# Pool's prologue in cross-attention: a one-column subtraction first, the rows of ones behind the first pair's low keys

**Trace summary.** How to read it: one execution, slowest core, us unless ns; L and a number is a source line. 1 busy time by engine, 2 the same in 40 slices (tenths; PEclk the granted TensorE clock), 3 DMA queues, 4 the chain that set the end, 5 groups by cost and what they waited for, 6 DMA issues and landing times. The chain is left out here.

```text
span 1364.8 us, 21431 instructions
## 1 busy us (share of the span) xinstructions
PE 1267.0 (93%) x8447; PEld 1007.4 (74%) x8447; DVE 867.7 (64%) x1135; ACT 882.1 (65%) x1546; POOL 409.9 (30%) x369
## 2 busy tenths in 40 slices
PE   6999999999999999899999999999999979888663
PEld 5988787878787878697878787888788734667422
DVE  5557676676657677646676657665757645657366
ACT  6768686777777776766777777686858412535242
POOL 5406152433434251322433424251606022030000
PEclk8999999999999999999999999999999979897886
DMA  4000000000000012200000000000000064252000
GB/s 173 2 1 20 1 20 1 20 12 9 20 1 16 1 36 62 67 1 1 20 17 5 20 1 20 1 20 1 16 1 4 1 203 63 34 69 33 1 0 16
DMA packets 29683, 34.62 MB, mean 25 GB/s; under 512 B 3984, under 2 KB 26000, under 8 KB 29328
## 3 DMA queue, kind: packets, MB, share of 16 engines
q1 hardware_dynamic: 27536, 29.83, 8.3%
q0 software_dynamic: 2048, 3.43, 1.8%
HBM read 25.89 MB, written 0.52 MB: 19 GB/s over the span
## 5 line engine op out<-in xcount | busy, mean ns | idle before, releaser
L536 DVE TENSOR_TENSOR prob_sum<-prob_sum,probs 128x1024 f32<-128x1024 f32 x224 | 261.7, 1221 | 170.6 <-ACT probs L437 169.9
L348 POOL TENSOR_TENSOR k_split<-probs,k_split 64x512 fp32r<-64x512 f32 x128 | 164.5, 1286 | 354.4 <-ACT probs L399 352.9
L513 DVE TENSOR_REDUCE step_max<-scores_a 128x2 f32<-128x1024 f32 x128 | 156.6, 1224 | 93.4 <-PE scores_a L639 93.3
L350 POOL TENSOR_TENSOR k_split<-probs,k_split 64x512 fp32r<-64x512 f32 x128 | 164.6, 1286 | 9.6
L437 ACT ACTIVATE probs<-scores_a 128x1024 f32<-128x1024 f32 x98 | 100.5, 1026 | 93.2 <-PE scores_a L652 93.2
L513 DVE TENSOR_REDUCE step_max<-scores_b 128x2 f32<-128x1024 f32 x128 | 155.7, 1216 | 0.1
L437 ACT ACTIVATE probs<-scores_b 128x1024 f32<-128x1024 f32 x98 | 100.5, 1026 | 55.5 <-PE scores_b L652 55.5
L340 POOL TENSOR_TENSOR w_lo<-w_raw,w_hi 128x768 fp32r<-128x768 f32 x16 | 38.5, 2405 | 305.4 <-ACT w_hi L366 298.3
L663 PE MATMUL out_ps<-probs,v_far 128*64 128x256 f32 x1024 | 118.0, 382 | 0.0
L663 PE MATMUL out_ps<-probs,v_near 128*64 128x256 f32 x1024 | 118.0, 382 | 0.0
L651 PE MATMUL scores_a<-q_twice,k_split 128*128 128x256 f32 x392 | 100.4, 289 | 0.2 <-ACT probs L437 0.2
(11 more groups left out here) (227 smaller groups left out, 2873.4 us busy)
## 6 DMA issues: line engine op xcount, KB each, us to landing
ctx_rows<-in_ctx_dram SPq DMA_DIRECT2D x10, 512.0 KB, 3.9
w_raw<-in_L_xattn_w_v_dram SPq DMA_DIRECT2D x14, 256.0 KB, 3.1
probs<-in_ctx_dram SPq DMA_DIRECT2D x6, 512.0 KB, 6.0
grouped<-dots_sb SPq DMA_DIRECT2D x16, 136.0 KB
grouped<-dots_sb POOLq DMA_DIRECT2D x16, 136.0 KB, 13.1
w_raw<-in_L_xattn_w_q_dram SPq DMA_DIRECT2D x16, 128.0 KB, 2.3
w_raw<-in_L_xattn_w_k_dram SPq DMA_DIRECT2D x16, 128.0 KB, 2.5
wo_pair<-in_L_xattn_w_o_dram SPq DMA_DIRECT2D x16, 128.0 KB, 2.0
```

Source lines behind the costliest of these rows:

```text
L348: pool.tensor_tensor(k_split[DH:P, A, keys], staged[0:DH], k_split[0:DH, A, keys].bitcast(F32), ALU.subtract).then_inc(k_low, 1)
L350: pool.tensor_tensor(k_split[0:DH, B, keys], staged[DH:P], k_split[DH:P, B, keys].bitcast(F32), ALU.subtract).then_inc(k_low, 1)
L513: dve.tensor_reduce(step_max[:, :, 1 - h, j - 1], scores[h][:, :, :], X, ALU.max).then_inc(max_done, 1)
L536: dve.tensor_tensor(prob_sum[:, h, :], prob_sum[:, h, :], probs[:, j % 2, h, :], ALU.add).then_inc(sum_done, 1)
```

**Timings so far.**

- median of 3 runs: 1367.49 us (1366.55 to 1367.82)
- the profiled execution: its own time, span in the trace: 1366.61 us, 1364.8 us
- busy: TensorE, ScalarE, VectorE, Pool: 93%, 65%, 64%, 30% of the span
- mean granted clock of TensorE: 0.967
- Pool's three memsets of `k_ones`, start and duration: 3.33 + 3.51, 8.97 + 3.51, 12.54 + 3.50 us
- end of ScalarE's first `w_hi`: 15.59 us
- DMA traffic of the context loads falls to zero: about 16.4 us
- first projection of the queries on TensorE: 21.53 to 22.70 us

**Reference program.**

```python
x = x + cross_attention(layernorm(x), ctx)      # the change acts here
x = x + self_attention(layernorm(x))
x = x + gated_ffn(x)

def cross_attention(q_in, ctx):                 # x: 2x256x256, ctx: 2x4096x256, 16 heads of 64
    q, k, v = q_in @ w_q, ctx @ w_k, ctx @ w_v
    attn = softmax(q @ k.T * 64 ** -0.5)        # per head, 256 x 4096
    return (attn @ v) @ w_o
```

**Patch.** Pool first subtracts one column of `ones` from another into a new tile `warm_pool`, which nothing reads. It then waits for the normalised rows and clears the half of `k_ones[:, A]`, no longer waiting for the identity. The first pair's `w_lo` comes directly behind that. The two fills with ones run after the first pair's sixteen subtractions of low keys, and TensorE waits for one more count at the same place as before.

```diff
@@ -140,6 +140,7 @@
         recip = prob_sum[:, A, 2 * SEQ:3 * SEQ]
         outT = r.sbuf("outT", [P, SEQ])
         ones = r.sbuf("ones", [P, DH])
+        warm_pool = r.sbuf("warm_pool", [P, 1])
         ramp = r.sbuf("ramp", [P, 2, BLOCK32])
 
         scores = [r.psum("scores_a", [P, 2, CHUNK]), r.psum("scores_b", [P, 2, CHUNK])]
@@ -325,14 +326,11 @@
             pool.memset(ones[:, :], 1.0).then_inc(consts_ready, 1)
             pool.memset(neg_max[:, :, :], 0.0).then_inc(consts_ready, 1)
             pool.wait_ge(consts_ready, 2)
-            pool.wait_ge(ident_made, IDENT)
-            pool.memset(k_ones[DH:P, A, :].bitcast(F32), 0.0).then_inc(consts_ready, 1)
+            pool.tensor_tensor(warm_pool[:, :], ones[:, 0:1], ones[:, 1:2], ALU.subtract).then_inc(consts_ready, 1)
             pool.wait_ge(consts_ready, 3)
             pool.wait_ge(norm_chain, NORMALISED)
-            pool.memset(k_ones[DH:DH + 1, A, :].bitcast(F32), 1.0).then_inc(consts_ready, 1)
+            pool.memset(k_ones[DH:P, A, :].bitcast(F32), 0.0).then_inc(consts_ready, 1)
             pool.wait_ge(consts_ready, 4)
-            pool.wait_ge(cleared_b, 1)
-            pool.memset(k_ones[0:1, B, :].bitcast(F32), 1.0).then_inc(consts_ready, 1)
 
             def body(it, b, i, parity):
 
@@ -350,13 +348,18 @@
                     pool.tensor_tensor(k_split[0:DH, B, keys], staged[DH:P], k_split[DH:P, B, keys].bitcast(F32),
                                        ALU.subtract).then_inc(k_low, 1)
                 pool.wait_ge(k_low, 2 * STEPS * (it + 1))
-            pool.wait_ge(consts_ready, 5)
+                if is_first(it):
+                    pool.memset(k_ones[DH:DH + 1, A, :].bitcast(F32), 1.0).then_inc(consts_ready, 1)
+                    pool.wait_ge(cleared_b, 1)
+                    pool.wait_ge(consts_ready, 5)
+                    pool.memset(k_ones[0:1, B, :].bitcast(F32), 1.0).then_inc(consts_ready, 1)
+                    pool.wait_ge(consts_ready, 6)
             for b in range(BATCH):
                 pairs_of_batch(pool, b, body)
 
             pool.affine_select(out=ramp[:, 0, :], in_=ramp[:, 0, :], compare_op=ALU.is_ge, fill=0.0, base=0,
                                pattern=[[1, BLOCK32]], channel_multiplier=-1).then_inc(consts_ready, 1)
-            pool.wait_ge(consts_ready, 6)
+            pool.wait_ge(consts_ready, 7)
 
         @block.scalar
         def _(act):
@@ -714,7 +717,7 @@
                 project_v(it, b, i, parity, STEPS - 2)
 
                 if is_first(it):
-                    pe.wait_ge(consts_ready, 5)
+                    pe.wait_ge(consts_ready, 6)
                 pe.wait_ge(max_chain, 2 * it + 2)
                 for qt in range(QT):
                     last = pe.transpose(k_ps[0][:, qt * P:(qt + 1) * P], neg_max[:, qt, :], ident[:, :])
```

**After the run.** New time over old: 0.9961, so close to no change.

| | before | changed |
|---|---|---|
| median of 7 runs each | 1367.82 us (1366.38 to 1368.32) | 1362.92 us (1359.6 to 1363.8) |
| ratio, 95% interval | | 0.9961 (0.9951 to 0.9971) |
| profiled execution, span | 1366.61, 1364.8 us | 1362.96, 1361.1 us |
| mean granted clock of TensorE | 0.967 | 0.969 |

A forecast was written before the change was run, and what follows sets the result against it. TensorE was busy 93% of the span and the heads' steady work a chain, so a prologue gain stays. One term, ScalarE's earlier start on the keys: 1367.49 - 3.4 = 1364.1 us, 8 times in 10 within 1362.2 to 1366.6.

The forecast's parts named there:

- The path: Prologue into the heads' chain: what comes earlier stays earlier, with Pool and ScalarE pacing the next steps in the same form.
- one term: ScalarE's start on the first keys: at 24.37 us instead of 27.77, 3.4 us gained; 2.4 if the clock still fell.
- Both halves of the term: TensorE before the first keys: no gap at 22.70 us, and six matmuls at full clock, 1.4 us instead of 2.54.
- The step that failed: Pool's first low weights: the one-column subtraction takes over their 7.10 us wait, so they run from 15.7 to 17.5 us.
- the prediction's second case: Pool's 7.10 us wait belongs to the program's place: only the memsets' 0.4 us won, 1367.1 us; within 0.2% had 0.32.
- The wait moved to 1.2 us: Pool's one-column subtraction at about 1.2 us takes the 7.10 us cost in the loads' shadow; the clear then runs 8.9 to 12.4.
- The fear that the cost could be worked off only once the traffic ends: Pool's prologue: cost worked off only once loads are quiet, weights end at 28.8 instead of 24.9, 1371.4 us; slower 0.06.
- The six matmuls of the first keys: TensorE's first key projection: about 1.4 us at full clock instead of 2.54, so the first keys are there at 24.1.

The follow-up runs named there:

- the second profile of the changed kernel: Changed kernel timed again, unaltered, beside the new order alone on one chip in five rounds: 1362.02 us against 1366.19 before, ratio 0.9967.

**Why the prediction was right on the time and wrong on what carries it.**

**The path and its term were right.** The prediction took 1364.1 us from one term: ScalarE starts on the first keys at 24.37 us instead of 27.77. It measured 24.23, and the lead of 3.54 us is still there at 62.93 us in the first pair and is 3.7 in the span (1364.8 to 1361.1). The median was 1362.92 us, and all seven executions (1359.6 to 1363.8) lay below the forecast, so its size was low: 4.9 us were gained and not 3.4. Both halves of the term are in the trace: TensorE's wait of 2.29 us for the low weights is gone, and the keys' projection runs at a granted clock of 1.00 instead of 0.53. With the gap filled by spare matmuls and Pool untouched, ScalarE got to the keys 1.36 us earlier, about 1.1 of it from the clock. On that the Trainium skill, "TensorE: Matmul & The Clock Gate", section "What's actually happening", says that the gate has two rates and runs freely, without a restart at the kernel's beginning. The traces agree: from 18.2 to 22.0 us the granted clock was 1.00 in both executions of the new order alone, and 0.55 to 0.58 in the kernel before and in both of the changed kernel.

**The main cause is the order, not the one-column subtraction.** The prediction said that the extra subtraction takes the wait of 7 us, which stood ahead of the first low weights, out of the way. With the new order alone, without that subtraction, the kernel took 1363.54 us against 1367.18 (ratio 0.9974, 0.9963 to 0.9985) and again 1363.48 against 1366.19 (0.9976, 0.9966 to 0.9987). With the subtraction alone, in the old order, it took 1367.36 against 1367.18 (0.9998, 0.9987 to 1.0009). Two fills with ones, 3.5 us each, stood ahead of the first low weights, and Pool's queue reached the first subtraction at 16.04 us; without them it reaches it at 12.49, and the low weights end at 22.44 instead of 24.93. It is only 3.5 us earlier because the clear of `k_ones` now waits for the normalised rows and starts at 8.98 us, where it had started at 3.33; a clear left in its old place ahead of the first subtraction was not tried. 22.44 is early enough, since the kernel before has the queries projected at 22.70 us. With the order alone they were there at 20.8, and TensorE still waited 1.67 us for the low weights, but its clock held, and ScalarE started on the keys at 24.18.

**The step that failed** is that attribution, and with it the prediction's second case: if the wait belonged to the program's place, only 0.4 us would be won. I let the wait begin when the high weights are there, 15.6 us. With the order alone the trace has Pool's two configuration instructions from 12.51 us, before the weights were made (15.06), and the wait ran beside ScalarE's work. That it began there rests on this record and on the lengths: counted from the high weights it would have been 5.6 and 5.9 us in the two executions, and ahead of no other first subtraction was it under 6.80. The profile before could not tell the two apart, since there the queue arrived 0.45 us after the weights. That the wait goes with the first subtraction of the program was right: with the one-column one in front it stands ahead of that, in the old order as in the new (10.68 and 10.23 us), and the first low weights then have none. The Trainium skill, "GPSIMD Engine Reference", section "2.1 Instruction dispatch", has a rule for it: the first call to newly loaded code pays a code load of about 6 us that no instruction shows. The traces agree in kind: in the kernel before, 7.10 us ahead of the first subtraction, and 5.92 without a releaser ahead of the first all-reduce over partitions:

```profile
1293.03 0.38 POOL L1545 PARTITION_ALL_REDUCE limits<-limits  x1 [5.92 <-issue]
```

**Sizes that were off.** The wait moved to 1.2 us was taken as 7.1 and was 10.23, because the loads of the context ran beside it; with the loads held back it was 7.19 (one execution). It cost nothing: Pool's clear ended at 15.18 instead of 12.4, still 0.4 us before the low weights could start, and these ended at 17.40, 4.8 us before TensorE took them up. The fear that the cost could be worked off only once the traffic ends was not borne out; it is slowed by 3 us, not stopped. The six matmuls of the first keys took 1.57 us and not 1.4, which did not count either, since ScalarE copied queries until 24.20.

**What the subtraction adds** was not settled. The changed kernel was 1.46 us ahead of the order alone in the medians of one chip, and faster in 43 of 48 pairs of executions, so some gain of its own is likely; but the ratios to the kernel before were only 0.0013 and 0.0009 apart, each time with overlapping intervals. The kept traces do not show where it would come from. With the order alone TensorE still waits 1.67 to 2.02 us for the low weights when its clock has stayed up, and once the clock fell behind that (0.62); with the subtraction there is no such wait. Yet at the first pair's transposition of the maximum the leads over the kernel before are 3.55 us with the subtraction and 3.57 without in the first profiles, and 3.17 and 2.95 in those of the one chip: 0.2 us at most.

**The rest of the measured gain** is open. The medians of the first timing fell by 4.9 us, those of the second by 4.2, and the trace accounts for 3.5 to 3.7. The interval of the second ratio (0.9956 to 0.9979, or 2.9 to 6.0 us) holds the 3.5; that of the first begins at 4.0. Executions of one kernel differ by some 4 us (1359.6 to 1363.8 for the changed one), and where TensorE's clock falls differs between them: the 1.34 us that the filled gap had won were lost at the change of batch, where its clock was 0.66 for 5 us. The program's last 48 matmuls took 12.05 and 12.10 us in the profiles of the kernel before and the changed one, but 13.42 to 13.66 in the second profile of the changed kernel and in those of the filled gap and of the order alone, because the clock rose later there. In that second profile of the changed kernel the lead over the kernel before was 3.3 us at the last pair (1053 us), 5.8 ahead of the last matmuls and 4.4 at the end, with the same Pool program. Such falls move a single execution by a microsecond or more; which of them made the extra in the medians was not shown.

**What to carry to other kernels.**

When an idle time without a releaser stands ahead of an engine's first instruction of a kind, ask when its queue gets there, not only when its inputs are ready: here the cost began at arrival, so long work that is wanted later should go behind it. A one-column instruction of the same kind early on moves the cost away, but gains only if what now stands between the two is short. And before a gain of a few microseconds is credited to the striking part of a change, run each part alone.

**What the runs showed of the hardware.**

- Pool's wait before its first subtraction is 6.80 to 7.19 us with little or no load traffic (7.10 in the kernel before, 6.80 with TensorE's gap filled, 7.19 with the loads held back), 8.15 and 8.55 where the traffic covered its first half (12.5 to 16.4 us), and 9.81 to 10.68 with traffic beside most of it. Memsets ahead of it pay no such wait: the first in Pool's program starts at 0.31 us.
- It does not wait for the inputs of the instruction that it serves: with the order alone the configuration instructions ahead of it are recorded at 12.5 us, where the inputs came at 15.06.
- After gaps of about the same length TensorE's clock went different ways: 1.00 behind 1.67 us; still 1.00 for the next 1.5 us behind 2.02 us, then 0.62 over a stretch; 0.53 behind 2.29. A lead of 1.3 us was lost at a fall of the clock 500 us later.
